# An attention block with a small gated network: eight relus move from ScalarE to VectorE

## The chip, the cores and the metric

One core of one Trainium2 chip runs the whole block. The metric is the device time of one execution in microseconds (us), as the median of several executions.

## The reference

The input `x` is [32, 256, 128] in float32: 32 sequences of 256 tokens. With `xn = layernorm(x)` the output is `x + attention(xn) + network(xn)`.

The attention has 16 query heads on 4 key heads of width 64. A router gives every token and head two of four nodes; in each node only its members can be attended to, and positions are counted within the node:

```
logits = xn @ wr                       # 16 heads x 4 nodes, the best two are kept
for n in range(4):
    p = position of the token within node n
    qr, kr = rope(q, p), rope(k, p)
    scores = qr @ kr.T / 8, masked by causality and membership
    outs[n] = softmax(scores) @ v
y = weighted sum of outs over the token's two nodes;   attention = y @ wo
```

The network is the part that the change touches. It has 64 gates (`Win`), each with 16 inner features:

```
s = xn @ Win + bin_                    # [.., 64]
h = relu(s[..., None] * W1 + b1)       # [.., 64, 16]
g = sum over the 16 of h * W2, + b2
network = g @ Wout + bout
```

## The kernel before

Every engine has an instruction list of its own, written out by hand: `steps(b, ...)` for one sequence `b`, called 32 times by `body`, with a `prologue` ahead and a `finish` behind. Nothing reorders it; engines meet only through semaphores (`wait_ge`). So an instruction that waits holds up all that stand behind it on its engine.

A sequence is worked on in eight pairs of heads (0 to 7), 16 heads (0 to 15). For a pair, TensorE (PE) projects q into PSUM (`project_q`), VectorE (DVE) multiplies it by cosines and sines (`multiply_q`, L1036), GpSimd (POOL) does so for k (`multiply_k`, L1369) and adds the rotated halves (`add_rotated`, L1378). PE then makes the scores of a pair in three parts (`scores(b, hp, part)`, L440 and L448). ScalarE (ACT) copies one half of a part out (`keep_later`, L727), DVE takes the maximum of that and the other half (`merge`, L1045) and then row maxima (`largest`, L1053; the far ones over 1024 columns, the near ones over 512). ACT makes two sets of exponentials for each head (`exps`, L742 and L744), DVE their reciprocals (`invert0`, `invert1`) and the product with the routing weight (`weigh1`), POOL scales the first set (`scale`, L1385: `scaled`), DVE adds the second (`combine`, L1079 and L1080: `probs`). PE transposes them (`transpose_probs`, L457), ACT copies them out (`keep_probsT`, L751), PE multiplies by v (`mix_values`, L468), ACT keeps the result (`keep_yT`, L762). At the end of a sequence PE projects it out together with the network's features (`project_out`).

The gates `s` of a sequence lie transposed in `sT` [128, 256], doubled over the partitions, so the 16 inner features make eight tiles `hT[:, c]` of [128, 256]. They are made on ACT by `relu(b, par, c)` (L720), one instruction each, between the work of pairs six and seven; five of the eight follow one another. `project_out` and `project_last` multiply them by `w2_out`, which holds W2 times Wout, and `bias_col`, made once in the prologue, holds b2 @ Wout + bout and is added by ACT to the output (L767).

The waits that the change and the prediction speak of:

- `scores(b, 7, 1)` on PE waits until all three merges of pair 6 are done (`scores_merged`).
- `keep_logits(b + 2)` on ACT writes the next gates into `sT` (L673) and waits before it until all eight tiles of sequence `b` are made, since it writes over that sequence's gates: `wait(act, relu_made, HC * (nb - 1))` with `nb = b + 2`, a count of 8 (b + 1). While ACT makes them itself, its own order sees to that.
- `transpose_probs(b, 10)` on PE waits for `keep_yT(b, 4)`, which stands on ACT behind `keep_logits(b + 2)` and both `exps` of head 12.
- `multiply_k(b + 1, 1)` on POOL stands behind `scale(b, 11)`, which waits for `invert0(b, 11)`; `add_rotated(b + 1, 1, 0)` waits for `multiply_q(b + 1, 1)`.

Of the kernel before, what the change touches and what calls it, by code (L numbers as in the profile page):

```python
# [22 lines left out]
HC = INNER // 2  # L23
# [25 lines left out]
def routed_attention_block(nc, x, wq, wk, wv, wr, wo, Win, bin_, W1, b1, W2, b2, Wout, bout, consts, out):  # L49
# [4 lines left out]
    with ctx:  # L54
        def sb(name, shape, dt=fp32):
            return ctx.enter_context(nc.sbuf_tensor(name, shape, dt))
# [25 lines left out]
        b2_sb = sb("b2_sb", [128, 1])  # L82
# [2 lines left out]
        w2_in = sb("w2_in", [128, INNER])  # L85
        w1_sb = sb("w1_sb", [128, HC])
        b1_sb = sb("b1_sb", [128, HC])
        w2_sb = sb("w2_sb", [128, HC])
        bout_in = sb("bout_in", [128, 1])
        bias_col = sb("bias_col", [128, 1])  # L90
# [106 lines left out]
        def wait(eng, s, value):  # L197

            if not (isinstance(value, int) and value <= 0):
                eng.wait_ge(s, value)  # L200
# [133 lines left out]
        def _(pe):  # L334
# [171 lines left out]
            def prologue():  # L506
                pe.wait_ge(consts_in, 32)
                transpose_x(0, 0)
                pe.wait_ge(gate_in, 16 * GATE_LOADS)
                logits(0, 0)  # L510
                pe.wait_ge(consts_made, 7)
                positions(0, 0)
                codes(0, 0)
                transpose_positions(0)
                for t in range(NG):
                    turn(0, t, score_banks[t])
                pe.wait_ge(weights_in, 16 * WEIGHT_LOADS)
                values(0, 0)
                mm(p_pt[:, 0:1], wout_two[0:64, :], b2_sb[0:64, :], start=True, stop=True).then_inc(bias_mm, 1)
                pe.wait_ge(weights_made, 6)  # L520
                project_k(0, 0, 0)
                project_q(0, 0, 0)
                project_q(0, 1, 0)
                project_k(0, 1, 0)
                transpose_x(1, 1)
                logits(1, 1)
                pe.wait_ge(bias_made, 1)
# [128 lines left out]
        def _(act):  # L656
# [56 lines left out]
                    fn(cos, cos, ACT.Sin, bias=quarter[:, 0:1], scale=-TURN).then_inc(done, 1)  # L713
                    fn(sin, sin, ACT.Sin, scale=-TURN).then_inc(done, 1)  # L714

            def relu(b, par, c):
                if c == 0:
                    act.wait_ge(sT_made, b + 1)
                    wait(act, out_mm, b)
                fn(hT[:, c], sT[:, par], ACT.Relu, bias=b1_sb[:, c:c + 1], scale=w1_sb[:, c:c + 1]).then_inc(relu_made, 1)  # L720

            def keep_later(b, hp, part):

                C = 3 * (b * HP + hp) + part
# [44 lines left out]
            def prologue():  # L769
                root(slice(0, 2 * NB), 1)  # L770
                keep_xT(0, 0)
                keep_logits(0, 0)
                slot_exps(0)
                keep_codes(0, 0)
                keep_positions(0)
                for t in range(NG):
                    keep_whole(0, t, score_banks[t])
                    absolutes(0, 0, t)
                keep_values(0, 0)
                trig(0, 0)  # L780
                root(slice(2 * NB, B * NB), 2)
                keep_k(0, 0)
                keep_k(0, 1)
                keep_xT(1, 1)
                keep_logits(1, 1)
                act.wait_ge(ffn_step, 2)

            def steps(b, par, more, more2):
                keep_later(b, 0, 0)
# [89 lines left out]
                    keep_outT(b - 1)  # L879
                exps(b, 9, 1)  # L880
                keep_yT(b, 3, par)
                relu(b, par, 0)
                relu(b, par, 1)
                exps(b, 10, 0)
                keep_later(b, 6, 0)
                exps(b, 11, 0)
# [4 lines left out]
                exps(b, 10, 1)  # L891
                keep_probsT(b, 9)
                keep_later(b, 6, 2)
                relu(b, par, 2)
                keep_later(b, 7, 0)
                exps(b, 11, 1)
                relu(b, par, 3)
                relu(b, par, 4)
                relu(b, par, 5)
                relu(b, par, 6)  # L900
                relu(b, par, 7)
                keep_later(b, 7, 1)
                if more2:
                    keep_logits(b + 2, par)
# [30 lines left out]
        def _(dve):  # L935
# [94 lines left out]
            def multiply_q(b, hp):  # L1030
# [6 lines left out]
                   p_qk[:, :].rearrange("p (c o i) -> p c o i", c=2, o=1).broadcast_to([128, 2, 2, N]),  # L1037
                   pair_cs[:, hp % 2].rearrange("p c (s i) -> p c s i", s=2), ALU.mult).then_inc(q_prod, 1)

            def merge(b, hp, part):  # L1040

                C, m = 3 * (b * HP + hp) + part, hp % 2
                dve.wait_ge(later_kept, C + 1)
                both = lambda t: t.rearrange("p (h j) -> p h j", h=2)
                tt(both(merged[:, m, 512 * part:512 * part + 512]), (p_sum, p_alt)[(hp + part) % 2][:, :, 0:256], both(later[:, (hp + part) % 2]),  # L1045
                   ALU.max).then_inc(scores_merged, 1)

            def largest(b, hp, far):

                H, m = b * HP + hp, hp % 2  # L1050
                dve.wait_ge(scores_merged, 3 * H + (2 if far else 3))
                cols, to = (slice(0, 1024), slice(0, 4)) if far else (slice(1024, 1536), slice(4, 8))
                nc.vector.tensor_reduce(neg_max[:, m, to], merged[:, m, cols].rearrange("p (a j) -> p a j", a=4),  # L1053
                                        AX.X, ALU.max, negate=True).then_inc(max_made, 1)

            def invert0(b, g):

                G = b * NH + g
                dve.wait_ge(exp0_made, G + 1)
                nc.vector.reciprocal(recip0[:, g % 2], total[:, g % RING].rearrange("p (n s) -> p s n", s=2)[:, 0]).then_inc(recip0_made, 1)  # L1060
# [7 lines left out]
            def weigh1(b, g, par):  # L1068

                dve.wait_ge(coef1_step, 2 * (b * NH + g) + 1)  # L1070
                tt(coef1[:, g % 2], p_exp[:, 384:386], wslot[:, par, :, g, 1], ALU.mult).then_inc(coef1_step, 1)

            def combine(b, g):

                G, r = b * NH + g, g % 2
                dve.wait_ge(coef1_step, 2 * G + 2)
                dve.wait_ge(scaled_made, 2 * G + 2)
                wait(dve, pt_mm, G - 1)
                stt(probs[:, r, 0:128], p_exp[:, 0:128], coef1[:, r, 0:1], scaled[:, r, 0:128], ALU.mult, ALU.add)  # L1079
                stt(probs[:, r, 128:384], p_exp[:, 128:384], coef1[:, r, 1:2], scaled[:, r, 128:384], ALU.mult, ALU.add).then_inc(probs_made, 1)  # L1080
# [45 lines left out]
            def prologue():  # L1126
# [27 lines left out]
                        last = nc.vector.tensor_copy(dst[rows, :], src[rows, :].rearrange("p (c h) -> p c h", h=2)[:, :, half])  # L1154
                last.then_inc(ffn_step, 1)
                dve.wait_ge(ffn_step, 1)
                for c in range(HC):
                    last = ts(w2_out[:, c, :], wout_two[:, :], w2_sb[:, c:c + 1], None, ALU.mult)
                last.then_inc(ffn_step, 1)
# [14 lines left out]
            def steps(b, par, more, more2):  # L1174
# [131 lines left out]
                    add_residual(b - 1, 1 - par)  # L1306
                invert1(b, 9)
                merge(b, 6, 0)
                weigh1(b, 9, par)
                combine(b, 9)  # L1310
                merge(b, 6, 1)
                invert0(b, 11)
                largest(b, 6, 1)
                invert1(b, 10)
                weigh1(b, 10, par)
                combine(b, 10)
                merge(b, 6, 2)
                if more:
                    multiply_q(b + 1, 1)
                invert1(b, 11)  # L1320
                largest(b, 6, 0)
                weigh1(b, 11, par)
                merge(b, 7, 0)
                combine(b, 11)
                merge(b, 7, 1)
                if more2:
# [163 lines left out]
```

## Time and profile before

| | us |
|---|---|
| median of 2 executions | 2444.05 (2443.22 and 2444.89) |
| profiled execution, its own time | 2443.67 |
| span from its first to its last instruction | 2441.8 |
| PE busy | 2272.5 (93%) |
| ACT busy | 2222.7 (91%) |
| DVE busy | 2019.4 (83%) |
| POOL busy | 1764.8 (72%) |

One sequence takes 74.08 us in the steady state (from 998.95 to 1073.03 us in the trace, between the same instruction of two sequences). Three engines are busy for most of the time and none for all of it, so the share of busy time doesn't name the bound; the order of events within one sequence has to be read.

### The profile page before, as it was taken

What the parts mean: (1) busy time and instruction counts of PE and PEld (TensorE: products, weight loads), DVE (VectorE), ACT (ScalarE), POOL (GpSimd) and SP (SyncE); (2) the same over time, 40 slices, a digit from 0 to 9 for tenths busy, and PEclk for the clock granted to TensorE, in tenths of its full rate; (3) what the DMA queues carried; (4) which work ended last, traced back from release to release, by engine and by line L of the source; (5) the groups of instructions that cost most, each with busy time, mean ns of one, the idle gap of its engine ahead of it and who ended that gap; (6) DMA issues with size and microseconds to landing.
All of it is one profiled execution on the core that took longest, in us unless ns stands there. A gap on an engine that the chain in (4) does not pass through costs nothing.

```text
span 2441.8 us, 57150 instructions
## 1 busy us (share of the span) xinstructions
PE 2272.5 (93%) x17506; PEld 1436.2 (59%) x17506; DVE 2019.4 (83%) x5459; ACT 2222.7 (91%) x6725; POOL 1764.8 (72%) x1807
## 2 busy tenths in 40 slices
PE   3899999999999999999999999999999999999998
PEld 1465666655666656666656566556666556666565
DVE  7798888898888898888988888988888988888876
ACT  3899999999999999999999999999999999999997
POOL 4677777777777777777777787777777777777775
PEclk9999999999999999999999999999999999999999
DMA  5223232232232222322232322222322323222220
GB/s 145 60 55 70 63 70 68 55 69 64 68 70 66 58 69 63 70 61 66 59 70 65 70 66 57 68 65 66 70 67 57 70 62 70 64 66 57 68 68 23
DMA packets 87247, 160.95 MB, mean 66 GB/s; under 512 B 21440, under 2 KB 52032, under 8 KB 86944
## 3 DMA queue, kind: packets, MB, share of 16 engines
q1 hardware_dynamic: 86944, 157.30, 28.0%
q8 instruction: 143, 2.34, 0.4%
q14 instruction: 160, 1.31, 0.2%
HBM read 14.61 MB, written 4.19 MB: 8 GB/s over the span
## 4 chain that ended last, share of the span: by engine, by line
PE 46%; ACT 21%; DVE 15%; issue 8%; POOL 6%; ACTq 0%; POOLq 0%; DVEq 0%
PE p_sum L440 12%; PE p_alt L440 9%; PE p_pt L457 6%; PE p_pt L468 5%; PE p_qk L408 4%; ACT hT L720 3%; DVE prod_q L1036 3%; DVE merged L1045 3%; POOL rot L1378 3%; ACT later L727 3%; POOL prod_k L1369 3%; PE p_qk L409 3%; DVE neg_max L1053 3%; ACT cs L714 3%; PE p_sum L448 2%
## 5 line engine op out<-in xcount | busy, mean ns | idle before, releaser
L1385 POOL TENSOR_SCALAR scaled<-exp,recip,wslot 128x128 f32<-128x128 f32 (+1 forms) x1024 | 510.2, 508 | 582.3 <-DVE recip L1060 582.3
L1369 POOL TENSOR_TENSOR prod_k<-k_sb,pair_cs 128x1024 f32<-128x1024 f32 x256 | 605.6, 2365 | 22.2 <-ACT k_sb L756 21.9
L1053 DVE TENSOR_REDUCE neg_max<-merged 128x4 f32<-128x1024 f32 (+1 forms) x512 | 473.5, 941 | 2.2
L440 PE MATMUL p_sum<-rot 64*128 64x256 f32 (+1 forms) x2048 | 416.1, 485 | 0.0
L440 PE MATMUL p_alt<-rot 64*128 64x512 f32 (+1 forms) x2048 | 414.5, 483 | 0.0
L1378 POOL TENSOR_TENSOR rot<-prod_q 128x512 f32<-128x512 f32 x256 | 328.8, 1284 | 38.7 <-PE p_sum L448 32.0
L1036 DVE TENSOR_TENSOR prod_q<-p_qk,pair_cs 128x1024 f32<-128x1024 f32 x256 | 311.3, 1216 | 44.7 <-PE p_qk L409 25.6
L1378 POOL TENSOR_TENSOR rot<-prod_k 128x512 f32<-128x512 f32 x256 | 326.3, 1275 | 18.3
L468 PE MATMUL p_pt<-probsT,v_sb 128*64 128x256 f32 (+1 forms) x2048 | 223.6, 339 | 87.5 <-ACT probsT L751 87.5
L457 PE MATMUL p_pt<-cst,probs 128*128 128x128 f32 x1536 | 267.8, 283 | 28.6 <-ACT yT L762 18.0
L751 ACT ACTIVATE probsT<-p_pt 128x384 f32<-128x384 f32 x512 | 247.2, 483 | 45.2 <-PE p_pt L457 44.6
L1045 DVE TENSOR_TENSOR merged<-p_sum,later 128x512 f32<-128x512 f32 x384 | 261.9, 682 | 22.6 <-ACT later L727 17.7
L1066 DVE RECIPROCAL p_exp<-total 128x2 f32<-128x2 f32 x512 | 84.7, 165 | 230.5 <-ACT p_exp L744 224.5
L1045 DVE TENSOR_TENSOR merged<-p_alt,later 128x512 f32<-128x512 f32 x384 | 261.2, 680 | 13.9 <-ACT later L727 13.6
L727 ACT ACTIVATE later<-p_sum 128x512 f32<-128x512 f32 x384 | 227.0, 591 | 45.9 <-PE p_sum L448 43.5
L727 ACT ACTIVATE later<-p_alt 128x512 f32<-128x512 f32 x384 | 227.5, 592 | 40.3 <-PE p_alt L448 38.7
L742 ACT ACTIVATE exp<-merged,neg_max 128x256 f32<-128x256 f32 x512 | 257.7, 503 | 0.4 <-DVE neg_max L1053 0.3
L742 ACT ACTIVATE p_exp<-merged,neg_max 128x256 f32<-128x256 f32 x512 | 244.4, 477 | 6.2 <-DVE probs L1080 2.1
L1080 DVE SCALAR_TENSOR_TENSOR probs<-p_exp,coef,scaled 128x256 f32<-128x256 f32 x512 | 243.3, 475 | 0.0
L468 PEld LDWEIGHTS p_pt<-probsT,v_sb 128*64 128x64 f32 x2048 | 124.4, 136 | 196.4 <-ACT probsT L751 115.6
L457 PEld LDWEIGHTS p_pt<-cst,probs 128*128 128x128 f32 x1536 | 173.2, 141 | 99.3 <-issue 79.3
L448 PEld LDWEIGHTS p_sum<-later_bf,row_bf 64*128 64x128 bf16 x2048 | 99.8, 94 | 184.2 <-issue 147.2
(159 smaller groups left out, 5069.2 us busy)
## 6 DMA issues: line engine op xcount, KB each, us to landing
pair_cs<-cs SPq DMA_DIRECT2D x1024, 128.0 KB, 2.3
code_pair<-code SPq DMA_DIRECT2D x512, 8.0 KB
x_ln<-in_L_attn_x_dram SPq DMA_DIRECT2D x32, 128.0 KB, 2.3
x_out<-in_L_attn_x_dram SPq DMA_DIRECT2D x32, 128.0 KB, 2.2
out_dram<-x_out SPq DMA_DIRECT2D x32, 128.0 KB, 2.2
wq_sb<-in_L_attn_wq_dram SPq DMA_DIRECT2D x1, 512.0 KB, 3.3
wo_sb<-in_L_attn_wo_dram SPq DMA_DIRECT2D x1, 512.0 KB, 4.4
cst<-shape_constants SPq DMA_DIRECT2D x1, 384.0 KB, 3.5
```

Of the source, the lines that this page charges most:

```text
L440: mm(to, q, key, start=(factor is code_pair), stop=False)
L457: last = nc.tensor.transpose(p_pt[:, 128 * j:128 * j + 128], probs[:, g % 2, 128 * j:128 * j + 128], ident)
L468: last = mm(p_pt[64 * h:64 * h + 64, at], v_sb[:, par, blk, vs], probsT[:, (2 * hp + h) % 4, cols], start=(blk == 0), stop=(blk == 1))
L727: fn(later[:, (hp + part) % 2].rearrange("p (h j) -> p h j", h=2), (p_sum, p_alt)[(hp + part) % 2][:, :, 256:512], ACT.Copy).then_inc(late ...
L742: fn(to[:, 128:384], merged[:, m, far:far + 256], ACT.Exp, bias=neg_max[:, m, 2 * s + h:2 * s + h + 1], accum_out=total[:, r, 2 + s:3 + s])
L751: fn(probsT[:, g % 4], p_pt[:, 0:384], ACT.Copy).then_inc(pt_made, 1)
L1036: tt(prod_q[:, hp % 2].rearrange("p c (s i) -> p c s i", s=2), p_qk[:, :].rearrange("p (c o i) -> p c o i", c=2, o=1).broadcast_to([128, 2 ...
L1045: tt(both(merged[:, m, 512 * part:512 * part + 512]), (p_sum, p_alt)[(hp + part) % 2][:, :, 0:256], both(later[:, (hp + part) % 2]), ALU.m ...
L1053: nc.vector.tensor_reduce(neg_max[:, m, to], merged[:, m, cols].rearrange("p (a j) -> p a j", a=4), AX.X, ALU.max, negate=True).then_inc(m ...
L1369: tt(prod_k[:, :, :].rearrange("p c (s i) -> p c s i", s=2), k_sb[:, kv % 2].rearrange("p c (o i) -> p c o i", o=1).broadcast_to([128, 2, ...
L1378: tt(rot[:, hp % 4, what], parts[:, 0], parts[:, 1], ALU.add).then_inc(rot_made, 1)
L1385: ts(scaled[:, r, cols], exp0[:, r, cols], recip0[:, r, n:n + 1], wslot[:, par, n, g, 0:1], ALU.mult, ALU.mult).then_inc(scaled_made, 1)
```

## The change

VectorE makes the eight tiles in place of ScalarE. It computes `max(w s, -b)`, which is `relu(w s + b) - b`; the missing `b` goes through the output weights once, in the prologue, and into `bias_col`. The eight instructions are not placed in a row: each stands between two steps of pairs six and seven in VectorE's list.

```diff
+        minus_b1 = sb("minus_b1", [128, HC])
...
                 values(0, 0)
-                mm(p_pt[:, 0:1], wout_two[0:64, :], b2_sb[0:64, :], start=True, stop=True).then_inc(bias_mm, 1)
+                pe.wait_ge(ffn_step, 2)
+                mm(p_pt[:, 0:1], wout_two[0:64, :], b2_sb[0:64, :], start=True, stop=False)
+                for c in range(HC):
+                    last = mm(p_pt[:, 0:1], w2_out[:, c, :], b1_sb[:, c:c + 1], start=False, stop=(c == HC - 1))
+                last.then_inc(bias_mm, 1)
...
-                relu(b, par, 0)
-                relu(b, par, 1)
                 exps(b, 10, 0)
...
                 keep_later(b, 6, 2)
-                relu(b, par, 2)
                 keep_later(b, 7, 0)
                 exps(b, 11, 1)
-                relu(b, par, 3)
-                relu(b, par, 4)
-                relu(b, par, 5)
-                relu(b, par, 6)
-                relu(b, par, 7)
                 keep_later(b, 7, 1)
...
+            def hinge(b, par, c):
+                if c == 0:
+                    dve.wait_ge(sT_made, b + 1)
+                    wait(dve, out_mm, b)
+                ts(hT[:, c], sT[:, par], w1_sb[:, c:c + 1], minus_b1[:, c:c + 1], ALU.mult, ALU.max).then_inc(relu_made, 1)
...
                 dve.wait_ge(ffn_step, 1)
+                ts(minus_b1[:, :], b1_sb[:, :], -1.0, None, ALU.mult)
...
                 merge(b, 6, 0)
+                hinge(b, par, 0)
                 weigh1(b, 9, par)
                 combine(b, 9)
+                hinge(b, par, 1)
                 merge(b, 6, 1)
+                hinge(b, par, 2)
                 invert0(b, 11)
                 largest(b, 6, 1)
+                hinge(b, par, 3)
                 invert1(b, 10)
                 weigh1(b, 10, par)
                 combine(b, 10)
+                hinge(b, par, 4)
                 merge(b, 6, 2)
+                hinge(b, par, 5)
                 if more:
                     multiply_q(b + 1, 1)
                 invert1(b, 11)
                 largest(b, 6, 0)
+                hinge(b, par, 6)
                 weigh1(b, 11, par)
                 merge(b, 7, 0)
+                hinge(b, par, 7)
                 combine(b, 11)
                 merge(b, 7, 1)
```

## Rows read from the trace of the kernel before

**Rows 1.** The page, busy time of each engine.
```profile
PE 2272.5 (93%) x17506; PEld 1436.2 (59%) x17506; DVE 2019.4 (83%) x5459; ACT 2222.7 (91%) x6725; POOL 1764.8 (72%) x1807
```

**Rows 2.** Windows: stretch, its length, busy time of PE, PEld, DVE, ACT, POOL.
```profile
1014.47:1022.53 8.06, 7.59 (x61) 4.55 (x57) 6.87 (x17) 8.06 (x26) 6.23 (x6) 1.00 0.12 35
...
1030.99:1052.00 21.01, 21.01 (x183) 12.80 (x183) 20.31 (x56) 19.05 (x65) 15.04 (x18) 1.00 0.24 54
998.95:1073.03 74.08, 70.54 (x548) 44.71 (x547) 61.91 (x167) 69.23 (x211) 54.53 (x57) 1.00 0.28 65
```

**Rows 3.** The chain that ended last, between 1006 and 1031 us: start, length, what.
```profile
1018.27 1.08 ACT hT L720 x2
...
1019.89 0.47 ACT sT L673
```

**Rows 4.** Timeline of PE: the scores of pair 7 part 1; the transposes of head 10.
```profile
1016.38 0.39 PE L440 MATMUL p_sum<-code_pair 64*128 64x512 bf16 x2
...
1022.53 0.52 PE L457 MATMUL p_pt<-cst,probs 128*128 128x128 f32 x3 [0.47 <-ACT yT L762]
```

**Rows 5.** Timeline of ACT: start, length, instruction, idle time before it in brackets.
```profile
1016.80 2.56 ACT L720 ACTIVATE hT<-sT,b_sb,w_sb 128x256 f32<-128x256 f32 x5
```

**Rows 6.** Waits of PE in one sequence, 998.95 to 1073.03: us, times, longest.
```profile
PE p_pt L468 <- ACT probsT L751: 2.7, 3, 1.5
```

**Rows 7.** DVE: one timeline row, then groups by line (busy us, mean ns, idle before).
```profile
1069.46 0.59 DVE L946 TENSOR_SCALAR xn<-x_ln,mean,rstd 128x128 f32<-128x128 f32 x2
...
L1080 DVE SCALAR_TENSOR_TENSOR probs<-p_exp,coef,scaled 128x256 f32<-128x256 f32 x512 | 243.3, 475 | 0.0
...
L1079 DVE SCALAR_TENSOR_TENSOR probs<-p_exp,coef,scaled 128x128 f32<-128x128 f32 x512 | 177.9, 347 | 15.4 <-issue 1.8 <-POOL scaled L1385 1.3 <-PE p_pt L457 0.7
...
L1140 DVE CAST freq_bf<-pair_cs 96x1024 bf16<-96x1024 f32 x1 | 0.7, 686 | 0.0
```

**Rows 8.** Timeline of DVE in the same stretch.
```profile
1012.11 0.68 DVE L1045 TENSOR_TENSOR merged<-p_alt,later 128x512 f32<-128x512 f32 x1
1012.71 0.16 DVE L1060 RECIPROCAL recip<-total 128x2 f32<-128x2 f32 x1
...
1015.09 0.69 DVE L1045 TENSOR_TENSOR merged<-p_sum,later 128x512 f32<-128x512 f32 x1
1016.54 1.23 DVE L1036 TENSOR_TENSOR prod_q<-p_qk,pair_cs 128x1024 f32<-128x1024 f32 x1 [0.76 <-PE p_qk L409]
```

**Rows 9.** Start of the program: timelines of DVE and of POOL.
```profile
55.15 1.73 DVE L946 TENSOR_SCALAR xn<-x_ln,mean,rstd 128x128 f32<-128x128 f32 x1
...
54.44 2.35 POOL L1369 TENSOR_TENSOR prod_k<-k_sb,pair_cs 128x1024 f32<-128x1024 f32 x1 [0.17 <-POOL rot L1378]
```

**Rows 10.** Within another sequence: timelines of DVE and of POOL.
```profile
891.26 1.33 DVE L1003 TENSOR_TENSOR sv<-sv,smax 128x64 f32<-128x64 f32 x1
...
891.24 1.27 POOL L1378 TENSOR_TENSOR rot<-prod_q 128x512 f32<-128x512 f32 x1
```

**Rows 11.** Timeline of POOL in the same stretch.
```profile
1011.40 1.27 POOL L1378 TENSOR_TENSOR rot<-prod_q 128x512 f32<-128x512 f32 x1
1012.64 1.27 POOL L1378 TENSOR_TENSOR rot<-prod_k 128x512 f32<-128x512 f32 x1
1013.90 0.98 POOL L1385 TENSOR_SCALAR scaled<-exp,recip,wslot 128x128 f32<-128x128 f32 x2
1014.85 2.35 POOL L1369 TENSOR_TENSOR prod_k<-k_sb,pair_cs 128x1024 f32<-128x1024 f32 x1
1017.91 1.27 POOL L1378 TENSOR_TENSOR rot<-prod_q 128x512 f32<-128x512 f32 x1 [0.71 <-PE p_sum L448]
```

**Rows 12.** Timelines of DVE and of POOL, beside `scaled`.
```profile
1024.26 0.21 DVE L981 TENSOR_TENSOR win<-win,ge 128x32 f32<-128x32 f32 x1
...
1024.10 1.04 POOL L1385 TENSOR_SCALAR scaled<-exp,recip,wslot 128x128 f32<-128x128 f32 x2 [1.57 <-DVE recip L1060]
```

**Rows 13.** Start of the program: timeline of PE.
```profile
47.35 1.19 PE L408 MATMUL p_qk<-xnT,wq_sb 128*128 128x256 f32 x2 [8.39 <-ACT k_sb L756]
```

More of the change, by code:

```diff
@@ L714, in trig @@
                     fn(sin, sin, ACT.Sin, scale=-TURN).then_inc(done, 1)
[L716 to L720, printed above, removed]
             def keep_later(b, hp, part):
@@ L785, in prologue @@
                 keep_logits(1, 1)
-                act.wait_ge(ffn_step, 2)
             def steps(b, par, more, more2):
```

## The prediction

> **What bounds the kernel now.** The page comes first: PE 93%, ACT 91%, DVE 83%, POOL 72% of the span [rows 1]. So no engine has much room, and the question is where in a sequence each is the late one. For that I took one sequence of the steady state, 74.08 us, and cut it into windows [rows 2]. PE is busy for 70.54 of the 74.08 us; from 1030.99 to 1052.00 it is busy without a pause. In the stretch of the relus, 1014.47 to 1022.53, ACT has no pause at all (8.06 of 8.06), PE pauses for 0.47 and DVE for 1.2. The chain that ended last agrees: PE up to 1014, then ACT through relus (L720), the next gates (`sT`, L673), four exponentials and `keep_yT` (L762) [rows 3], then PE again, whose transposes of head 10 started 0.47 us late because of `keep_yT` [rows 4]. The reader is to see two things. The relus are on the chain, 2.56 us for the five in a row [rows 5], so their removal is felt. But PE beside them lost only 0.47 us, so that is all that this stretch can return. PE's other waits in a sequence are three for `probsT`, 2.7 us together [rows 6]; the longest is 1.5, behind ACT's sines, far from the relus, and in the other two PE waits for the copy of what it has itself just transposed.
>
> I make the sum against the profiled execution's 2443.67 us, which is 0.4 below the median of 2444.05. A sequence counts 30 times in full (the last two lack the next sequences' work); 2% are 49 us, about what a measurement of this kernel can tell from no change, and that is 1.6 us in a sequence.
>
> **What is taken off.** Eight relus leave ACT, which frees 8 x 0.51 = 4.1 us there (2.56 / 5 [rows 5]). PE can gain 0.47 of it at most.
>
> **What is added: the instruction's own price.** The hinge has a near twin in the trace, `xn` (L946): the same VectorE instruction, one fp32 input in SBUF, two per-partition scalars, output in SBUF, 128 columns for the hinge's 256. A pair takes 0.59 us, and a VectorE instruction of that width with a scalar lasts 0.35 (L1079), so one holds the queue for about 0.25 [rows 7]. The second 128 columns cost 0.13 if one column passes at a time (0.475 - 0.347, L1080 against L1079 [rows 7]), or 0.065 if two do, as in the cast of 1024 columns in 0.69 us [rows 7] where a product of 1024 takes 1.23 [rows 8]. So 0.32 to 0.38; I take 0.32, since the cast too is a one-input instruction from SBUF to SBUF. Eight make 2.6 us (to 3.0).
>
> A page of the Trainium skill, "VectorE: DVE Perf Modes", in its section on the TRN2 errata, gives an SBUF instruction 58 cycles plus half its columns in the doubled mode, as an estimate 0.19 us for the hinge. By that price eight would make 1.6 us; the trace's twin with half the columns already takes 0.25, so the row decides.
>
> **What is added: waits for POOL.** At the start of the program `xn`, the twin, was issued at 55.15 while POOL's `prod_k` ran from 54.44 to 56.79, and took 1.73 us instead of 0.35: it ended at 56.88, 0.09 after POOL's [rows 9]. Within the loop an all-SBUF sum of 64 columns took 1.33 us beside POOL's `rot` and again ended 0.08 after it [rows 10]. So such a DVE instruction, issued while POOL runs a two-input one, ends about 0.08 after POOL does. The kernel before hardly ever meets this: nearly every VectorE instruction beside POOL's long ones reads PSUM or is a reduction. The hinge is of the kind that waits, and POOL is busy for 6.23 of the 8.06 us there [rows 2].
>
> I now walk through the stretch with the hinges in it; "before" marks a start in the trace as it is. Hinge 0 costs 0.32. Hinge 1 is issued at 1012.4, in `rot` (1011.40 to 1012.67 [rows 11]), and ends at 1012.75. The second merge follows (before 1012.11 [rows 8]). Hinge 2 is issued at 1013.35, in the next `rot` (to 1013.91 [rows 11]), and ends at 1014.0. The reciprocal of head 11 (before 1012.71 [rows 8]) is at 1014.0 and so 1.3 late, so `scaled` of head 11 comes about 0.3 later, at 1014.3 (before 1013.90), and `prod_k` at 1015.25, for 2.35, until 1017.6 [rows 11]. The far maxima take DVE's queue from 1014.1 to 1015.25. Hinge 3 thus meets the very start of `prod_k`. Either it is released (case one): then head 10 is combined from 1016.0, and hinge 4, issued at 1016.65, is caught by the same `prod_k` and ends at 1017.7. Or it is caught itself (case two), ends at 1017.7, and head 10 is combined from 1018.1. The third merge of pair 6 (before 1015.09 [rows 8]) starts at 1017.7 or 1019.05. It has to be done before PE's part 1 of pair 7, which began at 1016.38 [rows 4], 0.6 after that merge's end: PE gets there 2.0 or 3.4 us late.
>
> `multiply_q` (before 1016.54 [rows 8]) starts at 1018.6 or 1020.0. POOL's `rot` of q follows 0.14 after its end (1017.77 to 1017.91 before [rows 8, 11]) and that of k 1.25 later, so hinge 6, issued about 0.7 after the end of `multiply_q`, waits for the one and hinge 7 for the other. Hinge 7 ends 1.23 + 0.14 + 1.25 + 1.27 + 0.08, that is 4.0 us, behind the start of `multiply_q`: at 1022.6 or 1024.0.
>
> **A new wait on ACT.** The write of the next gates needs all eight tiles. It started at 1019.89 [rows 3], right behind ACT's own relus; now it waits for hinge 7, 2.7 or 4.1 us later. Behind it stand in ACT's queue the exponentials of head 12 and `keep_yT` (4), and behind that PE's transposes of head 10 (2.6 us from 1019.89 to 1022.53 [rows 3, 4]). So PE resumes 2.7 or 4.1 us late. From there the order and the distances are those of before: PE is then full for 21 us [rows 2] and nothing behind it can catch up, while the later queues move with it. The two delays of PE aren't added; the later contains the earlier.
>
> Which case, I can't tell from the trace; the two times are within 0.05 us. By the trace a two-input DVE instruction ran at its normal 0.21 us beside POOL's `scaled` [rows 12], which speaks for a release. I take the middle, 3.4 us.
>
> "GPSIMD Engine Reference" of the Trainium skill says in its key points that GpSimd and VectorE contend whenever VectorE has two SBUF inputs or runs in a two-port mode, whatever GpSimd does. By that rule `scaled` too would hold hinge 3 until `prod_k` stands behind it, which is case two, 2571; by the row it is case one, 2526. The row is of a two-input sum, not of the hinge's kind, so it doesn't settle it.
>
> **The rest.** In the prologue PE makes 16 more short matmuls and DVE one small instruction. They stand ahead of a wait of 8.39 us that PE has for the copy of k [rows 13], and the bias is wanted behind DVE's long run of statistics, so I cost them at nothing. A pair of long ones takes 1.19 us there [rows 13], so eight pairs are 9.5 at most and could stick out by 1.1, once. No DMA is moved; SP's table copies behind `multiply_q` (b + 1, 1) shift with the rest, and serve a pair of the next sequence.
>
> The sum: 30 x 3.4 = 102, and 2 for the last two sequences: 2443.67 + 104, or 2548. Ends: 30 x 2.7 + 1 gives 2526, 30 x 4.1 + 4 gives 2571; with 0.38 per hinge, 0.5 more in a sequence, 2586.
>
> **Rivals.** First, the hinges don't wait for POOL, or hardly. For it speaks only that the twin itself was seen waiting in the prologue alone. Then five of them come before the third merge, 1.6 us, of which PE has 0.6 to spare: 1.0. Hinge 7 would end at 1020.8, which makes the gates 0.9 late. So 30 x 1.0: 2473, within 2%.
>
> Second, on the other side: ACT's relief decides. The place is `keep_yT`, and PE recovers its 0.47: 31 x 0.47 = 15, which gives 2429; with the two short waits for `probsT` too, 1.2 more (2.7 - 1.5 [rows 6]), 2393. It needs the five hinges ahead of the third merge to cost less than PE's 0.6 us of slack, thus under 0.12 each, where the twin takes 0.25. DVE's 1.2 us of pause don't cover 2.6.
>
> Third, it is worse than forecast: the delay brings small all-SBUF routing steps of DVE under POOL's long instructions further on, and POOL waits for VectorE in turn. With 1 to 2 us more in a sequence, 2580 to 2610.
>
> That the change doesn't do what it says I give nothing: the algebra is exact and the relus are gone from ACT's list.
>
> **Chances.** Forecast, both cases: 0.72. No waits for POOL: 0.17. Relief: 0.06, of which 0.03 beyond 2%. Worse: 0.05. The range reaches from the first rival, 2470, to the forecast's end with the dearer hinge, 2590, and leaves under 0.2 out. Slower by over 2%: 0.72 + 0.05 less 0.02 for a forecast that falls short. Within 2%: 0.17 + 0.03 + 0.02. Faster: 0.03.
>
> **What would show it.** Mean duration of the new group near 1.0 us instead of 0.4, with single hinges of 1 to 2 us that end 0.08 after a `prod_k` or `rot`; ACT idle before `sT`, released by DVE's `hT`, some 2 to 3 us; PE idle before part 1 of pair 7, released by `merged`; a sequence of 77 to 78 us. Wrong would be: hinges at 0.4 us throughout (first rival), or no wait before `sT` and no PE pause (second).

## The result and the profile after

The kernel after the change takes 2607.81 us (median of 2 runs, 2607.10 to 2608.52) against 2444.05 us. The ratio is 1.067 with an interval of 1.0653 to 1.0688: slower by 6.7%. The forecast had the sign and most of the mechanism and fell short in size: 2548, with a range that ended at 2590. It had no term for TensorE's clock, it took the middle of two cases where the dearer one holds, and it had the start of POOL's `rot` wrong.

The page of the changed kernel, busy time of each engine, answers to [rows 1], and the group of the new instructions says already most of it (busy us, mean ns).

```profile
PE 2335.4 (90%) x17522; PEld 1470.7 (56%) x17522; DVE 2218.1 (85%) x5716; ACT 2125.3 (82%) x6469; POOL 1765.3 (68%) x1807
...
L1035 DVE TENSOR_SCALAR hT<-sT,w_sb,minus_b 128x256 f32<-128x256 f32 x256 | 229.5, 896 | 0.0
```

ACT went from 91% to 82%, and nobody was served by it. A hinge takes 0.90 us on average. PE is busy for 63 us more than before with the same work and 16 short matmuls; that is the first sign of a lower clock.

The timeline of DVE in a steady sequence of the changed kernel (start, length, instruction). To compare with the rows of before take 62.56 us off, so that `multiply_q` (b + 1, 0) lies at the same place.

```profile
1071.20 1.22 DVE L1026 TENSOR_TENSOR prod_q<-p_qk,pair_cs 128x1024 f32<-128x1024 f32 x1
...
1073.60 1.39 DVE L1035 TENSOR_SCALAR hT<-sT,w_sb,minus_b 128x256 f32<-128x256 f32 x1
...
1075.75 0.52 DVE L1035 TENSOR_SCALAR hT<-sT,w_sb,minus_b 128x256 f32<-128x256 f32 x1
1076.19 0.68 DVE L1042 TENSOR_TENSOR merged<-p_alt,later 128x512 f32<-128x512 f32 x1
1076.79 0.40 DVE L1035 TENSOR_SCALAR hT<-sT,w_sb,minus_b 128x256 f32<-128x256 f32 x1
...
1078.30 2.52 DVE L1035 TENSOR_SCALAR hT<-sT,w_sb,minus_b 128x256 f32<-128x256 f32 x1
...
1082.10 0.68 DVE L1042 TENSOR_TENSOR merged<-p_sum,later 128x512 f32<-128x512 f32 x1
...
1084.81 0.99 DVE L1035 TENSOR_SCALAR hT<-sT,w_sb,minus_b 128x256 f32<-128x256 f32 x1
...
1086.39 0.69 DVE L1035 TENSOR_SCALAR hT<-sT,w_sb,minus_b 128x256 f32<-128x256 f32 x1
```

The timeline of POOL in the same stretch, to be laid beside it.

```profile
1073.56 1.28 POOL L1384 TENSOR_TENSOR rot<-prod_q 128x512 f32<-128x512 f32 x1
1074.80 1.32 POOL L1384 TENSOR_TENSOR rot<-prod_k 128x512 f32<-128x512 f32 x1
1077.36 0.99 POOL L1391 TENSOR_SCALAR scaled<-exp,recip,wslot 128x128 f32<-128x128 f32 x2 [1.25 <-DVE recip L1057]
1078.32 2.35 POOL L1375 TENSOR_TENSOR prod_k<-k_sb,pair_cs 128x1024 f32<-128x1024 f32 x1
1084.39 1.26 POOL L1384 TENSOR_TENSOR rot<-prod_q 128x512 f32<-128x512 f32 x1 [3.72 <-DVE prod_q L1026]
1085.61 1.32 POOL L1384 TENSOR_TENSOR rot<-prod_k 128x512 f32<-128x512 f32 x1
```

Read the two together. Hinge 0 is held by `rot` of q, hinge 1 by `rot` of k, hinge 3 by `prod_k` for its whole length (issued at 1078.30, done at 1080.82, POOL done at 1080.67), hinges 6 and 7 again by the two `rot`. Each of the five held ones ends 0.15 after the POOL instruction that holds it. Where POOL pauses, hinge 2 takes 0.40, and so do hinges 4 and 5. The pattern is the same, within some hundredths of a us, in all sequences but the last: 1387, 516, 397, 2516, 403, 406, 989 and 692 ns. The last sequence is a control that the kernel itself contains. POOL has no next sequence to multiply for, and all eight hinges take 0.40, as its first does:

```profile
2574.51 0.40 DVE L1035 TENSOR_SCALAR hT<-sT,w_sb,minus_b 128x256 f32<-128x256 f32 x1
```

 Behind hinge 3 the third merge of pair 6 starts at 1082.10, or 1019.54 in before's time, 4.45 us late [rows 8].

The timeline of PE of the changed kernel, and its windows over the same work (length, busy PE, PEld, DVE, ACT, POOL, granted clock, DMA share, GB/s).

```profile
1082.85 0.61 PE L441 MATMUL p_sum<-code_pair 64*128 64x512 bf16 x2 [3.36 <-DVE merged L1042]
...
1089.86 0.55 PE L458 MATMUL p_pt<-cst,probs 128*128 128x128 f32 x3
```

```profile
1082.85:1084.95 2.10, 2.10 (x6) 0.80 (x8) 2.10 (x5) 0.10 (x1) 0.56 (x1) 0.50 0.00 0
1084.95:1088.34 3.39, 3.39 (x24) 2.33 (x21) 3.39 (x8) 2.10 (x7) 1.98 (x2) 0.87 0.00 0
1088.34:1089.86 1.52, 1.52 (x22) 1.06 (x20) 1.52 (x6) 1.52 (x8) 0.93 (x2) 1.00 0.00 0
...
846.40:849.79 3.39, 3.39 (x15) 2.73 (x12) 3.39 (x8) 1.43 (x4) 1.97 (x2) 0.50 0.00 0
...
982.33:1061.42 79.09, 72.26 (x549) 45.57 (x548) 68.09 (x175) 66.14 (x204) 54.69 (x57) 0.98 0.27 61
822.87:903.23 80.36, 73.53 (x549) 46.34 (x548) 68.23 (x175) 66.24 (x204) 54.59 (x57) 0.96 0.26 60
```

The same work of PE in the kernel before, from part 1 of pair 7 to the wait for `keep_yT`:

```profile
1016.38:1022.06 5.68, 5.68 (x49) 3.64 (x48) 5.08 (x13) 5.68 (x21) 3.85 (x5) 1.00 0.07 22
```

PE stands still for 3.36 us, and when it goes on its granted clock is 0.50, the lower of its two levels (1.2 for 2.4 GHz). What took 5.68 us takes 7.01 (1082.85 to 1089.86). In one sequence of four, from the sixth on, the lower level lasts longer, as the window from 846.40 shows. Four sequences in a row take 79.09, 79.10, 78.90 and 80.36 us, 79.36 on average, where one took 74.08: 5.28 more, and 31 times that is 164, all of the loss.

The chain that ended last, of the changed kernel (start, length, what):

```profile
1078.37 2.44 DVE hT L1035
...
1082.19 0.61 DVE merged L1042
...
1082.85 2.31 PE p_sum L441 x6
```

Before, the chain went through ACT here [rows 3]; now it goes through the hinge, the merge and PE's part 1. ACT's write of the next gates (`sT`) comes right behind the logits (`lg`), and those wait for PE, not for hinge 7:

```profile
1086.78 0.28 ACT L676 ACTIVATE lg<-p_misc 128x128 f32<-128x128 f32 x1 [0.66 <-PE p_misc L353]
1087.12 0.47 ACT L678 ACTIVATE sT<-p_misc,bin_sb 128x256 f32<-128x256 f32 x1
```

### The profile page after: what moved, and what is told of

It reads as the page before. It is cut to its first block, busy times and chain, and to the rows that moved or that the text cites. A ratio compares the mean times of both kernels' runs of the same rounds, so it can differ in the third digit from the quotient of the medians.

```text
span 2605.0 us, 57182 instructions
## 1 busy us (share of the span) xinstructions
PE 2335.4 (90%) x17522; PEld 1470.7 (56%) x17522; DVE 2218.1 (85%) x5716; ACT 2125.3 (82%) x6469; POOL 1765.3 (68%) x1807
## 4 chain that ended last, share of the span: by engine, by line
PE 39%; DVE 25%; POOL 17%; issue 11%; ACT 3%; POOLq 0%; ACTq 0%; DVEq 0%
PE p_sum L441 10%; POOL prod_k L1375 8%; PE p_alt L441 8%; POOL rot L1384 6%; DVE hT L1035 6%; PE p_pt L469 5%; DVE merged L1042 4%; DVE neg_max L1050 4%; PE p_pt L458 4%; POOL scaled L1391 3%; DVE prod_q L1026 3%; PE p_qk L409 2%; DVE probs L1077 2%; PE p_qk L410 2%; PE p_sum L449 2%
## 5 line engine op out<-in xcount | busy, mean ns | idle before, releaser
L441 PE MATMUL p_sum<-rot 64*128 64x256 f32 (+1 forms) x2048 | 437.8, 507 | 0.0
L441 PE MATMUL p_sum<-code_pair 64*128 64x256 bf16 (+1 forms) x1024 | 174.4, 337 | 107.0 <-DVE merged L1042 107.0
L1035 DVE TENSOR_SCALAR hT<-sT,w_sb,minus_b 128x256 f32<-128x256 f32 x256 | 229.5, 896 | 0.0
```

The lines of the kernel that those rows point to most:

```text
L441: mm(to, q, key, start=(factor is code_pair), stop=False)
L1035: ts(hT[:, c], sT[:, par], w1_sb[:, c:c + 1], minus_b1[:, c:c + 1], ALU.mult, ALU.max).then_inc(relu_made, 1)
```

## The experiments

Two readings stood at first: that the hinges wait for POOL's two-input instructions and that this is nearly all of the loss, or that it is the VectorE time as such. Later ones ask what the clock costs, which catch matters, and where the hinges could stand.

**The same work in a form that isn't read twice at a time.** The hinge becomes a reduction over one element, at the same eight places. It leaves out the weights, the biases and the relu.

```diff
-                ts(hT[:, c], sT[:, par], w1_sb[:, c:c + 1], minus_b1[:, c:c + 1], ALU.mult, ALU.max).then_inc(relu_made, 1)
+                nc.vector.tensor_reduce(hT[:, c], sT[:, par].rearrange("p (j o) -> p j o", o=1), AX.X, ALU.max).then_inc(relu_made, 1)
```

> Each hinge is replaced by a row reduction over one element (256 columns read from the gates, 256 written to the same tile, same places, same waits), a kind of VectorE instruction that ran beside GpSimd's products without waiting in the trace of before. It leaves the weights, the biases and the relu out of the gates. Theory (the hinges wait for GpSimd's two-input instructions, and TensorE pays for its pause with a lower clock): all eight last about 0.41 us, none over 0.5; TensorE reaches part 1 of pair 7 about 1.0 us late instead of 3.9, its granted clock stays at 1.00, and the time is 2455 to 2485. Rival (it is VectorE's queue time, 2.6 us in a sequence, and the order of its list): the time stays at 2590 or more, since the queue time is the same.

Measured: 2463.1 us, ratio to before 1.0082 (1.0067 to 1.0097). Group, PE's part 1 and the window of a sequence in this run:

```profile
L1035 DVE TENSOR_REDUCE hT<-sT 128x256 f32<-128x256 f32 x256 | 104.5, 408 | 0.0
...
950.92 0.39 PE L441 MATMUL p_sum<-code_pair 64*128 64x512 bf16 x2 [0.64 <-DVE merged L1042]
...
932.69:1007.38 74.69, 70.47 (x549) 44.70 (x548) 65.08 (x175) 66.08 (x203) 54.31 (x57) 1.00 0.28 65
```

It is a VectorE instruction as long as a free hinge (0.41 and 0.40), at the same places, and none waits. A sequence costs 0.61 us more than before; the other 4.7 of the 5.3 come from the waiting and from what it brings with it. So queue time explains only those 0.61 us, and the second reading falls.

**Reading through one port.** The tile is padded to 258 columns, and the hinge reads three runs of 85 with a gap, while it writes 255 in a row. It is still a scaled maximum from SBUF to SBUF. One column is left out and a part of the gates stand one or two columns off, so the network's part of the result is wrong.

```diff
-                ts(hT[:, c], sT[:, par], w1_sb[:, c:c + 1], minus_b1[:, c:c + 1], ALU.mult, ALU.max).then_inc(relu_made, 1)
+                ts(hT[:, c, 0:255], sT[:, par].rearrange("p (o j) -> p o j", o=3)[:, :, 0:85],
+                   w1_sb[:, c:c + 1], minus_b1[:, c:c + 1], ALU.mult, ALU.max).then_inc(relu_made, 1)
```

> As after, but the hinge reads 3 runs of 85 columns that do not touch each other and writes 255 columns in one run (the gates' columns are thus shifted by one or two in part, and one column is left out). In the run before, the view of 2 and 3 runs was joined to one of 258 columns when the kernel was built, so it tested nothing. Theory (a hinge waits because it is read through two ports, and uneven outermost dimensions of source and target forbid that): all eight last 0.45 to 0.55 us and none waits; 2460 to 2495. Rival (every one-input VectorE instruction with scalars from SBUF waits for GpSimd's products, whatever its view): hinges up to 2.5 us and 2600 to 2640.

Measured: 2495.2 us, ratio 1.0211 (1.0197 to 1.0225), 0.2 above the range that was expected. Timelines of DVE and POOL and the sequence in this run:

```profile
959.87 0.53 DVE L1035 TENSOR_SCALAR hT<-sT,w_sb,minus_b 128x255 f32<-128x255 f32 x1
...
959.89 2.35 POOL L1378 TENSOR_TENSOR prod_k<-k_sb,pair_cs 128x1024 f32<-128x1024 f32 x1
...
943.72:1019.38 75.66, 70.47 (x549) 44.70 (x548) 65.99 (x175) 66.08 (x204) 54.38 (x57) 1.00 0.28 64
```

The hinge 0.02 us ahead of `prod_k`, which took 2.52 us in the changed kernel, takes 0.53, like every other. So it isn't the kind of instruction that waits but the way its tile is read. The Trainium skill, "VectorE: DVE Perf Modes", section "What auto-detection actually checks", has a one-source instruction between SBUF tiles use both read ports if the outermost dimensions (of those longer than one) of source and destination are both even, or equal; 3 runs into a row of 255 are neither. The trace agrees with both sides of that: 0.53 us for 255 columns and no wait, against 0.40 for 256 and a wait beside POOL.

**A first try at the same.** Padded tiles too, with a view of 2 x 129 into 3 x 86.

```diff
-                ts(hT[:, c], sT[:, par], w1_sb[:, c:c + 1], minus_b1[:, c:c + 1], ALU.mult, ALU.max).then_inc(relu_made, 1)
+                ts(hT[:, c].rearrange("p (o j) -> p o j", o=3), sT[:, par].rearrange("p (o j) -> p o j", o=2),
+                   w1_sb[:, c:c + 1], minus_b1[:, c:c + 1], ALU.mult, ALU.max).then_inc(relu_made, 1)
```

> The full computation. The tiles of gates and features are padded to 258 columns, and the hinge reads them as 2 runs of 129 and writes them as 3 runs of 86. Theory (the hinge waits because it is read through two ports at once, half a row through each; a page of the Trainium skill, VectorE: DVE Perf Modes, in its part on the two-port mode, names an even outermost dimension, or an odd and equal one, as the condition, which this view does not meet): all eight last about 0.48 us at one column at a time and none waits for GpSimd; five of them are 1.9 us ahead of the third merge, TensorE is 1.3 us late, 2465 to 2495. Rival (the view makes no difference): hinges of 0.4 to 2.5 us as in after, and 2600 to 2615.

Measured: 2609.77 us, ratio 1.068 (1.0664 to 1.0696). The group in the profile of this run, with hinges of 0.90 us on average as in the changed kernel:

```profile
L1035 DVE TENSOR_SCALAR hT<-sT,w_sb,minus_b 128x258 f32<-128x258 f32 x256 | 230.5, 900 | 0.0
```

Such a row gives the number of columns and not their runs; the run with gaps above is printed as 128x255 as well. The shapes that the trace keeps for each instruction tell the two apart: here [258] is written and [258] is read, in the run above [255] is written and [85, 3] is read. So the runs without a gap had been joined before the chip saw them, what ran is the changed kernel with two more columns, and it tells nothing of the condition.

**The two hinges at the dear place left out.** Hinges 3 and 4 run for the first sequence alone, so two of the eight tiles are wrong afterwards. The waits count six tiles in place of eight.

```diff
-                ts(hT[:, c], sT[:, par], w1_sb[:, c:c + 1], minus_b1[:, c:c + 1], ALU.mult, ALU.max).then_inc(relu_made, 1)
+                if c not in (3, 4):
+                    ts(hT[:, c], sT[:, par], w1_sb[:, c:c + 1], minus_b1[:, c:c + 1], ALU.mult, ALU.max).then_inc(relu_made, 1)
+                elif first(b):
+                    ts(hT[:, c], sT[:, par], w1_sb[:, c:c + 1], minus_b1[:, c:c + 1], ALU.mult, ALU.max)
...
```

> As after, but hinges 3 and 4 (those ahead of the third merge of pair 6 that meet GpSimd's product for k) are made for the first sequence alone; two of the eight feature tiles are thus wrong later on. Theory (hinge 3 waits 2.5 us for that product, and everything behind it with it): TensorE's part 1 of pair 7 is 1.5 us late instead of 3.9, its clock does not fall, and the next bound is the gates' write behind hinge 7, some 2.2 us late: 2495 to 2530. Rival (all hinges cost alike): two eighths of the loss of 164 us go, 2567.

Measured: 2518.63 us, ratio 1.0311 (1.0294 to 1.0328). Waits within one sequence of this run (us, times, longest):

```profile
ACT sT L678 <- DVE hT L1036: 2.0, 1, 2.0
...
PE p_pt L458 <- ACT yT L761: 1.6, 1, 1.6
...
PE p_sum L441 <- DVE merged L1045: 0.6, 1, 0.6
```

This is the other half of the forecast by itself. Part 1 of pair 7 has a pause of 0.6 us before it and is 1.1 us late (8.88 us behind `multiply_q` (b + 1, 0), before 7.74), the clock stays at 0.998, and now ACT's write of the gates stands 2.0 us for hinge 7 and PE 1.6 behind it: the path that was worked out. A sequence takes 76.46 us, 2.4 more than before. In the changed kernel that wait exists but is covered, as PE is later still.

**PE kept busy in the pause.** Eighteen matmuls that nobody reads stand ahead of part 1 of pair 7.

```diff
+                if more2:
+                    pe.wait_ge(xnT_made, b + 3)
+                    for n in range(18):
+                        mm(p_misc[:, 0:128], ident, cst[:, 0:128], start=True, stop=True)
```

> As after, and TensorE makes 18 matmuls more of 128 columns (fp32, to a bank that nobody uses then, their result is overwritten) ahead of part 1 of pair 7, in the pause of 3.4 us where it waits for VectorE's merge. Theory that the pause costs a second time, through the clock that was granted at 0.50 for some 2 us behind it: the clock there is 1.00, the stretch from part 1 to the transposes of head 10 is 1.3 us shorter, the sequences of 80.4 us are gone, and the time is 2550 to 2575. Rival (the clock's fall is hidden behind something else that is late): 2603 to 2612, or above it by what the extra matmuls stick out.

Measured: 2589.29 us, ratio 1.0599 (1.0583 to 1.0615). ACT, PE and the windows of this run:

```profile
1001.88 0.47 ACT L682 ACTIVATE sT<-p_misc,bin_sb 128x256 f32<-128x256 f32 x1 [0.88 <-DVE hT L1039]
...
1004.52 0.52 PE L458 MATMUL p_pt<-cst,probs 128*128 128x128 f32 x3 [0.64 <-ACT yT L765]
...
998.20:1001.48 3.28, 3.28 (x21) 2.09 (x20) 3.28 (x7) 0.87 (x2) 2.33 (x2) 1.00 0.02 5
...
976.19:1054.94 78.75, 74.49 (x585) 48.97 (x584) 69.11 (x175) 66.07 (x204) 54.48 (x57) 1.00 0.27 62
```

The clock holds (0.997 over the run), the long fourth sequence is gone, and 18 us come back, fewer than expected. The rows say why: with PE at full clock, hinge 7, the gates and `keep_yT` end last (0.88 and 0.64 us of wait). So of the loss 0.6 us in a sequence belongs to the clock, and behind it lies the bound that the prediction had named. The added matmuls end some 0.6 us after part 1 could have started (the merge before it starts at 996.87, part 1 at 998.20, which is 1.33 later where the changed kernel has 0.75). PE's wait of 0.64 for `keep_yT` behind them covers that; a run below with half as many, which end in time, gives the same.

**Hinge 0 freed.** Of the eight hinges the first becomes the reduction, so tile 0 is wrong.

```diff
+                if c == 0:
+                    nc.vector.tensor_reduce(hT[:, c], sT[:, par].rearrange("p (j o) -> p j o", o=1), AX.X, ALU.max).then_inc(relu_made, 1)
+                else:
...
```

> As after, but hinge 0 alone is the row reduction of the first run (feature tile 0 is thus wrong), which does not wait for GpSimd. In after, hinge 0 was issued at 1073.60, 0.04 us behind the start of GpSimd's rot, and held 1.0 us by it; the walk of the prediction had it beside scaled. Theory (that one catch is worth about 0.9 us in every sequence, since all behind it follow, and the pause of TensorE shrinks from 3.4 to 2.5): 78.2 us or less in a sequence, 2560 to 2585. Rival (the later catches by the second rot and by the product for k give it back): 79.3 in the mean, 2600 or more.

Measured: 2605.65 us, ratio 1.0659 (1.0641 to 1.0677). Timelines of DVE and POOL in this run:

```profile
1074.38 0.40 DVE L1036 TENSOR_REDUCE hT<-sT 128x256 f32<-128x256 f32 x1
1075.54 1.45 DVE L1038 TENSOR_SCALAR hT<-sT,w_sb,minus_b 128x256 f32<-128x256 f32 x1
...
1074.33 1.29 POOL L1387 TENSOR_TENSOR rot<-prod_q 128x512 f32<-128x512 f32 x1
1075.57 1.27 POOL L1387 TENSOR_TENSOR rot<-prod_k 128x512 f32<-128x512 f32 x1
```

Nothing is won, against the 2560 to 2585 expected. Hinge 0 no longer waits, so hinge 1 comes earlier, 0.03 us before `rot` of k starts and still within `rot` of q, and waits for `rot` of k instead. The catches stand in for each other: whichever it is, DVE goes on when `rot` of k ends, and the next in line is `prod_k`.

**Both together**: hinge 0 freed and nine matmuls in the pause (half of the eighteen, at the same place).

```diff
+                if more2:
+                    pe.wait_ge(xnT_made, b + 3)
+                    for n in range(9):
+                        mm(p_misc[:, 0:128], ident, cst[:, 0:128], start=True, stop=True)
...
```

> Hinge 0 as in the run beside it, and nine more matmuls of TensorE in the pause ahead of part 1 of pair 7, so that the clock stays at 1.00. What is left is what the prediction's case two described: hinges 1, 2, 3, 6 and 7 caught, the gates' write behind hinge 7, full clock. Theory (the forecast's terms were right and it lacked these two): 77.9 us in a sequence, 4.1 or less above before, 2560 to 2572. Rival (something else that I have not seen is in the loss): 2585 or more.

Measured: 2587.41 us, ratio 1.0585 (1.057 to 1.0601), a sequence of 78.70 us at a clock of 0.997. PE's part 1 and its transposes of head 10 in this run:

```profile
1075.13 0.39 PE L441 MATMUL p_sum<-code_pair 64*128 64x512 bf16 x2 [1.35 <-DVE merged L1049]
...
1082.03 0.52 PE L458 MATMUL p_pt<-cst,probs 128*128 128x128 f32 x3 [1.23 <-ACT yT L765]
```

This misses the 2560 to 2572 expected and lies in the rival's range. The clock is again worth 18 us, and freeing hinge 0 is worth next to nothing here too (78.70 against 78.75 us in a sequence): hinge 1 takes 1.45 us in its stead. Hinges 3, 6 and 7 wait as before, hinge 2 doesn't. The rest is what the forecast's dearer case really costs in this kernel: 4.6 us in a sequence, not 4.1.

**The prologue by itself.** The kernel before, with the wait and the eight added pairs of matmuls for the bias, which then holds b once too often.

```diff
+                pe.wait_ge(ffn_step, 2)
+                mm(p_pt[:, 0:1], wout_two[0:64, :], b2_sb[0:64, :], start=True, stop=False)
+                for c in range(HC):
+                    last = mm(p_pt[:, 0:1], w2_out[:, c, :], b1_sb[:, c:c + 1], start=False, stop=(c == HC - 1))
+                last.then_inc(bias_mm, 1)
```

> The kernel before, relus on ScalarE, with the change's prologue on TensorE alone (its wait and its sixteen short matmuls; the bias then holds b once too often). Theory (hidden): 2443 to 2446. Rival (the wait for the output weights delays the k projection and so the first sequence): up to 1.5 us more, no part of the 164.

Measured: 2443.78 us, ratio 1.0002 (0.9993 to 1.0011). It is hidden, within 0.1%.

**The ceiling.** The kernel before, with no relu after the first sequence, whose tiles are used again.

```diff
             def relu(b, par, c):
...
+                if first(b):
+                    fn(hT[:, c], sT[:, par], ACT.Relu, bias=b1_sb[:, c:c + 1], scale=w1_sb[:, c:c + 1]).then_inc(relu_made, 1)
```

> The kernel before with the relus made for the first sequence alone: no gates afterwards on any engine, the feature tiles of sequence 0 are used again. It is the ceiling of what moving them off ScalarE can give. Theory (only the transposes of head 10 waited for them): 73.6 us in a sequence, 2424 to 2434. Rival (ScalarE's 4 us a sequence are worth more further on, at the sines): 2400 or less.

Measured: 2425.93 us, ratio 0.993 (0.9916 to 0.9944), a sequence of 73.58 us, 0.50 less than before. So about 0.7% is what moving the relus off ACT could give in this order of the work.

**Another place.** All eight in a row, between `invert0` and `invert1` of head 8, where DVE waited for ACT's sines; a semaphore lets them start once the last product that reads the old `hT` is done. The whole of the reference is computed.

```diff
+                    if n == HC - 1:
+                        last.then_inc(h_read, 1)
...
-                    wait(dve, out_mm, b)
+                    wait(dve, h_read, b)
...
                 invert0(b, 8)
+                for c in range(HC):
+                    hinge(b, par, c)
                 invert1(b, 8)
```

> The full computation. All eight hinges stand in a row ahead of the reciprocal of head 8, where VectorE waits 6.5 us for ScalarE's sines; TensorE counts its last read of the feature tiles, and hinge 0 waits for that. Theory (only the place was wrong: what hurts is a hinge that holds up VectorE's merges while GpSimd multiplies): they still wait for GpSimd, about 1 and 2 us in two places, but end within VectorE's pause or at most 0.5 us behind it; ScalarE is rid of the relus, the transposes of head 10 start without their 0.47 us, and the time is 2425 to 2440. Rival (the hinges stick out of the pause and push heads 8 and 9, or taking the relus off ScalarE gives nothing): 2444 to 2470.

Measured: 2428.12 us (2427.14 to 2428.49), ratio 0.9937 (0.9925 to 0.995). Timelines of DVE and POOL and the sequence in this run:

```profile
918.13 5.55 DVE L1037 TENSOR_SCALAR hT<-sT,w_sb,minus_b 128x256 f32<-128x256 f32 x8 [0.55 <-PE p_misc L484]
924.13 0.17 DVE L1065 RECIPROCAL p_exp<-total 128x2 f32<-128x2 f32 x1 [0.45 <-ACT p_exp L745]
...
917.87 2.36 POOL L1371 TENSOR_TENSOR prod_k<-k_sb,pair_cs 128x1024 f32<-128x1024 f32 x1
920.21 1.40 POOL L1387 TENSOR_SCALAR scaled<-exp,recip,wslot 128x128 f32<-128x128 f32 x2
921.58 1.29 POOL L1380 TENSOR_TENSOR rot<-prod_k 128x512 f32<-128x512 f32 x1
...
918.38:991.96 73.58, 70.36 (x549) 44.70 (x548) 68.35 (x176) 65.98 (x204) 54.72 (x57) 1.00 0.28 66
```

Hinges are caught here as well, one by `prod_k` for 2.25 us and one by `rot` for 1.35: the eight take 5.55 us, where eight free ones in a row would take 2.6 (0.40 + 7 x 0.32). But DVE still waits 0.45 us for ACT after them, so nobody is late, and the sequence is as short as without any relu. This version is 6.9% faster than the changed kernel and 0.6% faster than the kernel before, which is small but outside the interval.

The rows also show what `scaled`, a one-input instruction, does beside hinges. The pair of them takes 1.40 us where 0.98 was usual [rows 11]. Of the four hinges issued beside it three take 0.40. The fourth, the last before `rot`, takes 0.49 and ends at 921.76, which is 0.15 after the second `scaled`, like the held ones:

```profile
920.84 0.77 POOL L1387 TENSOR_SCALAR scaled<-exp,recip,wslot 128x256 f32<-128x256 f32 x1
...
L1037 DVE TENSOR_SCALAR hT<-sT,w_sb,minus_b x2: 402/444/487, 920.9 to 921.3; 128x256 f32<-128x256 f32 x2
```

So in a row of hinges it is mostly `scaled` that waits, and it holds a hinge for 0.09 us at most.

## Why the prediction was short

*That the hinge waits for POOL* was right, and it decides: a form that doesn't wait brings 2463, the hinge 2608. Its own price was right: a free hinge is recorded at 0.40 us and holds the queue for 0.32, as it was estimated from the rows. The first rival, no waits, was put at 2473, and its run gave 2463.

*The middle between two cases* was the first wrong step. "Which case, I can't tell from the trace" was true; "I take the middle, 3.4 us" was a mean over two cases of which every sequence had to be in the one or in the other. Hinge 3 is caught in all sequences but the last (2.51 to 2.52 us each time). This is 0.7 us in a sequence, or 21 of the 60 us that were missing.

Why it is caught 0.02 us before `prod_k` starts is not shown. The row with `scaled` [rows 12] is of a two-input sum, as the prediction said, and didn't settle it. In its key points "GPSIMD Engine Reference" of the Trainium skill names VectorE instructions in a two-port mode among those that GpSimd contends with. From that the prediction took that `scaled` would hold hinge 3 until `prod_k` stood behind it, and this led to the right case. The rows allow it: `scaled` runs until 1078.35, 0.05 us past the issue of hinge 3. They also allow that `prod_k` alone holds it. The run with the hinges beside the sines decides neither, as three of its hinges passed `scaled` and one ended behind it.

*The walk* had hinge 0 free and hinge 1 released at the end of `rot` of q, at 1012.75. In fact hinge 0 was caught, because `rot` of q came 0.4 us earlier (1073.56, so 1011.00; before 1011.40 [rows 11]): ACT without its first two relus finished head 10 sooner, and POOL moved. The walk had changed ACT's list but left POOL's starts as they were. The run with hinge 0 freed shows that this alone costs nothing; what was missing is that DVE isn't let go between the two `rot`. It goes on at the end of that of k, and only then come the second merge (1076.19) and hinge 2, done at 1077.19, so 1014.63, for a forecast of 1014.0. The third merge came at 1019.54 instead of the 1019.05 of the dearer case: 0.5 us, 15 in all.

*"From there the order and the distances are those of before"* was the second wrong step, and a cost with no term in the sum at all: the clock. The dearer case had PE 3.4 us late at part 1, so a pause of about this length was in the forecast, without a price for what comes behind it. The pause of 3.36 us lets PE go on at 0.50. From part 1 to the transposes of head 10 PE lost 1.33 us and saved the 0.47 of `keep_yT`, so that it went from 3.91 late to 4.77 late. One sequence in four loses about 1.3 more. Filling the pause gave back 0.6 us in a sequence, 18 in all.

So in a sequence: 3.4 forecast, 0.7 for the case, 0.5 for the walk, 0.6 for the clock, which makes 5.2 of the 5.28 measured; 30 x 1.8 = 54 of the 60 us between 2548 and 2608. The prediction's "worse" rival had the size, 2580 to 2610, and the wrong mechanism: what it named was waits further on in the sequence.

*The new wait on ACT* was worked out rightly and was not seen where it was looked for. Hinge 7 ends at 1087.08, so 1024.52 for a forecast of 1024.0, and the gates' write follows at 1087.12. But ACT hardly waits: PE at half clock brings the logits just as late. With the clock kept (0.88 us) or hinges 3 and 4 gone (2.0 us) the wait stands in the trace. Of the four signs two came true: a mean of 0.90 us with single long hinges (they end 0.15 after POOL, not 0.08), and PE's pause behind `merged`. The idle ACT did not, and the sequence was to be 77 to 78 us and is 79.4.

*ACT's relief* was bounded by PE's 0.47 us; measured without any relu it is 0.50. *The prologue at nothing* holds, 1.0002.

What stays open: why one sequence in four keeps the lower clock longer, and exactly how long before the start of a POOL instruction a hinge is caught. 0.02 and 0.03 us were seen caught, each time while the POOL instruction ahead of it was still running. In the run with the hinges beside the sines, the hinge issued 0.31 us before `rot` of k got through with 0.49 us. Nothing between was tried.

## What to carry to other kernels

A short VectorE instruction with one SBUF input and an SBUF output, of the kind that reads through two ports, costs, among GpSimd's long two-input ones, the rest of the GpSimd instruction and not its own length; it belongs where VectorE waits for something else anyway, or has to be read in a form that takes one port. When a step turns on which of two cases holds, price both and give a chance to each, since the middle happens in no iteration. And when a new pause of TensorE comes out as several us, add a term for the clock after it and take the ranges wider.

## What had not been expected of the hardware

- A hinge that is issued 0.02 or 0.03 us ahead of GpSimd's start, while GpSimd's instruction before that one still runs, is held for the whole of the next: 2.52 us beside a `prod_k` of 2.35, and 1.45 beside a `rot` of 1.27.
- After a pause of 3.36 us TensorE went on at 0.50, and 5.68 us of work took 7.01; with matmuls in the pause, or with pauses of 0.6 to 1.6 us, the clock of the whole run stayed at 0.997 or more.
- The maximum with two runtime scalars took 0.53 us for 255 columns read in three runs, against 0.40 for 256 in one: as it doesn't wait, the slower form takes 4.3% off the whole kernel (2495 against 2608).
- Beside a row of hinges, GpSimd's one-input `scaled` pair took 1.40 us instead of 0.98, while three of the four hinges took their usual 0.40: the contention runs the other way too.
